# Keeping VectorE's own order with drains in place of a semaphore, in a sparse graph-attention layer

## The chip, the cores and the metric

One core of a Trainium2 chip runs the kernel. The metric is device microseconds of one execution, from the first to the last instruction with what lies around them; a median of runs is compared with a median of runs.

## The reference, cut to what matters

```python
def _L0_gnn_ref(x, adj, W, a):
    NEG_INF = -9000000000000000.0
    ALPHA = 0.2
    h = x @ W
    ...
    s_src = h @ a_src
    s_dst = h @ a_dst
    e = jax.nn.leaky_relu(s_src[:, None] + s_dst[None, :], negative_slope=ALPHA)
    e = jnp.where(adj > 0, e, jnp.float32(NEG_INF))
    attention = jax.nn.softmax(e, axis=1)
    h_prime = attention @ h
    return h_prime
...
h = jnp.maximum(_layernorm(x, axis=-1), 0.0)
x = x + _L0_gnn_ref(h, adj, L0_gnn_W, L0_gnn_a)
```

There are 8192 nodes with 128 features. `adj` is an 8192 x 8192 matrix of int32, 268 MB, in which about one entry in 2048 is set, so that a node has some four neighbours.

## The kernel before, in words

The order of every engine is written out by hand, in one block for each engine, with semaphores between them.

First, the start. SyncE loads `x` in five groups of tiles. For each group VectorE makes mean, variance and the reciprocal root (`statistics`: L529 to L550, a chain of small operations that need each other); ScalarE (L402) and GpSimd (L325) normalise, TensorE transposes and projects, and ScalarE brings the rows of `h` with both scores to SBUF (L417) and to a table in HBM. ScalarE's first five masks are placed between these steps.

Then 32 batches of two tiles of 128 nodes. A batch of `adj` comes in 8 units of 1 MB; the loads run one batch ahead and each waits until the mask of the unit that lay in its buffer is made. ScalarE turns a unit into a mask (L438). TensorE packs the mask, 16 columns to a word (L958, L960). VectorE takes the largest words of each row (`find_words`, L591 to L595), decodes them into at most 8 neighbours and some further ones (`decode`, L602 to L644), and writes their indices (L629). GpSimd gathers the neighbours' rows by them (L341). Two and three batches later VectorE forms the logits (`logits`, L699 to L709) and, behind ScalarE's exponential, the weighted sum (`weighted_sum`, L715 to L733: 16 operations of 128 x 128 in a batch); SyncE stores. Nodes with more than 8 neighbours are noted (`make_records`, `place_wide`, `note_unfit`) and summed apart in two groups (`wide_index`, `wide_logits`, `wide_sum`); the second of these, with GpSimd's scatter at L369, ends the kernel. A dense version behind a branch is not run with these inputs.

VectorE keeps its own order in this way: each operation whose result a later one of VectorE needs adds one to the semaphore `dve_step` (`done.add`), and `settled()` makes the next operation wait until the count so far is reached. Operations that signal another engine instead (L550, L629, L658, L676, L709 and the last L733) are not in the count. Such a wait rides on the next operation, or stands as an instruction of its own ahead of it where that operation has a second wait, and ahead of L550 too. [rows 9] shows the latter, where the sequencer's part is called DVEq.

Of the kernel before, what the change touches and what calls it, by code (L numbers as in the profile page):

```python
# [4 lines left out]
P = 128  # L5
N = 8192
F = 128
# [4 lines left out]
FOUR = 4  # L12
FOURS = TILES // FOUR
BATCH = 2
# [12 lines left out]
BIT_COLS = 512  # L27
BITS = N // BIT_COLS
# [48 lines left out]
def gat_kernel(nc, x, adj, W, a, out):  # L77
# [7 lines left out]
    with ctx:  # L85
# [111 lines left out]
        dve_step = sem("dve_step")  # L197
# [301 lines left out]
        def _(dve):  # L499
            done = Count(dve_step)  # L500

            def settled():

                dve.wait_ge(dve_step, done.value())
# [3 lines left out]
            done.add(v.memset(ones[:], 1.0))  # L508
            done.add(v.memset(ones_b[:], 1.0))
            done.add(v.memset(zeros[:], 0.0))  # L510
            done.add(v.memset(wide_base[:], 1.0))
            done.add(v.memset(node_base[:], 0.0))
            done.add(v.memset(unfit_all[:], 0.0))
            done.add(v.memset(unfit[:], 0.0))
            done.add(v.memset(minus_half[:], -0.5))
            dve.wait_ge(iotas, 6)
            done.add(v.tensor_scalar(ident[:], diff, 0.0, None, ALU.is_equal))
            done.add(v.tensor_scalar(before[:], diff, 0.0, None, ALU.is_gt))
            done.add(v.tensor_copy(column_1[:], column))
# [4 lines left out]
            def statistics(k):  # L524
# [3 lines left out]
                for t in range(lo, hi):  # L528
                    done.add(v.bn_stats(stats[:, t - lo], x_all[:, t, :]))  # L529
                settled()  # L530
                for t in range(lo, hi):
                    done.add(v.bn_aggr(mv_all[:, t, :], stats[:, t - lo]))  # L532
                settled()
                done.add(v.tensor_scalar(var_e[:, lo:hi], mv_all[:, lo:hi, 1], EPS, None, ALU.add))
# [3 lines left out]
                done.add(v.tensor_scalar(square.bitcast(i32), var_e[:, lo:hi].bitcast(i32), 1, None, ALU.arith_shift_right))  # L538
                settled()
                done.add(v.tensor_scalar(rstd[:, lo:hi].bitcast(i32), square.bitcast(i32), -1.0, float(MAGIC),  # L540
                                         ALU.mult, ALU.add))
                for _ in range(NEWTON_STEPS):
                    settled()
                    done.add(v.tensor_tensor(square, rstd[:, lo:hi], rstd[:, lo:hi], ALU.mult))
                    settled()
                    done.add(v.scalar_tensor_tensor(factor, square, -0.5, var_e[:, lo:hi], ALU.mult, ALU.mult))
                    settled()
                    done.add(v.scalar_tensor_tensor(rstd[:, lo:hi], factor, 1.5, rstd[:, lo:hi], ALU.add, ALU.mult))
# [9 lines left out]
            for c in range(BITS):  # L558
                done.add(v.tensor_scalar(bit_ident[:, c], ident[:], float(1 << c) / 2, None, ALU.mult))

            done.add(v.tensor_scalar(key_tmp, key_parts[:, 0], ident[:, 0:1], 1.0 / BIT_COLS, ALU.mult, ALU.mult))
            settled()
            done.add(v.tensor_scalar(rest[:, 0], key_parts[:, 1], ident[:, 1:2], 256.0 / BIT_COLS, ALU.mult, ALU.mult))
            settled()
            done.add(v.tensor_tensor(key_tmp, key_tmp, rest[:, 0], ALU.add))
            settled()
            done.add(v.tensor_scalar(fence[:], ident[:, 2:3], -0.5, None, ALU.mult))
# [4 lines left out]
            done.add(v.tensor_reduce(r_sum[:], r_sums[:], AX.X, ALU.add))  # L573
# [9 lines left out]
            done.add(v.memset(w_gathered[:], 0.0))  # L583
# [4 lines left out]
            def find_words(i, b):  # L588
                bank = banks[:, WORD_BANKS[i % 2][b]]
                dve.wait_ge(part_packed, i * UNITS + PARTS * (b + 1))  # L590
                done.add(v.max(words[:, b, 0:8], bank))  # L591
                settled()
                v.match_replace(rest[:, b], words[:, b, 0:8], bank, -float(1 << BITS)).then_inc(words_read, 1)  # L593
                dve.wait_ge(words_read, i * BATCH + b + 1)
                done.add(v.max(words[:, b, 8:16], rest[:, b]))  # L595

            def decode(par, lo=0, hi=BATCH):
# [3 lines left out]
                done.add(v.tensor_scalar(wi[0][:, B], words[:, B], float(BIT_COLS), None, ALU.mult))  # L602
                settled()
                done.add(v.tensor_scalar(wi[1][:, B], wi[0][:, B], BIT_COLS - 1, None, ALU.bitwise_and))
                done.add(v.tensor_scalar(wi[2][:, B], wi[0][:, B], 9, None, ALU.arith_shift_right))
                settled()
                done.add(v.tensor_scalar(wf[0][:, B], wi[2][:, B], float(1 << (BITS - 1)), None, ALU.add))
                settled()

                done.add(v.tensor_scalar(wi[0][:, B], wf[0][:, B].bitcast(i32), 23, None, ALU.logical_shift_right))  # L610
                done.add(v.tensor_scalar(top_bit[:, B], wf[0][:, B].bitcast(i32), 0x7F800000, None, ALU.bitwise_and))
                settled()
                done.add(v.scalar_tensor_tensor(cand[:, B, 0:WIDE], wi[0][:, B], float(BIT_COLS), wi[1][:, B], ALU.mult, ALU.add))
                done.add(v.tensor_tensor(wf[1][:, B], wf[0][:, B], top_bit[:, B].bitcast(f32), ALU.subtract))
                settled()

                done.add(v.tensor_scalar(wi[2][:, B], wf[1][:, B].bitcast(i32), 23, None, ALU.logical_shift_right))
                done.add(v.tensor_scalar(top_bit[:, B], wf[1][:, B].bitcast(i32), 0x7F800000, None, ALU.bitwise_and))
                settled()
                done.add(v.scalar_tensor_tensor(cand[:, B, WIDE:], wi[2][:, B], float(BIT_COLS), wi[1][:, B], ALU.mult, ALU.add))  # L620
                done.add(v.tensor_tensor(wf[2][:, B], wf[1][:, B], top_bit[:, B].bitcast(f32), ALU.subtract))
                settled()
                for b in range(lo, hi):
                    done.add(v.max(top[:, b, 0:8], cand[:, b]))
                settled()
                done.add(v.tensor_scalar(skip[:, B], top[:, B, 0:SLOTS], float(EXP_BIAS), SKIP, ALU.is_lt, ALU.mult))
                done.add(v.tensor_scalar(valid[:, par, B], top[:, B, 0:SLOTS], float(EXP_BIAS), None, ALU.is_ge))
# [3 lines left out]
                done.add(v.tensor_scalar(masked[:, par, B], valid[:, par, B], 1.0, MASKED, ALU.subtract, ALU.mult))  # L631

                done.add(v.tensor_reduce(unfit[:, 0, B], wf[2][:, B], AX.X, ALU.max))
                done.add(v.tensor_copy(unfit[:, 1, B], wf[0][:, B, WIDE - 1]))

                done.add(v.tensor_scalar(cand_half[:, B], cand[:, B], float(EXP_BIAS), 0.5, ALU.is_ge, ALU.subtract))
                settled()
                done.add(v.tensor_reduce(unfit[:, 2, B], cand_half[:, B], AX.X, ALU.add))

                for b in range(lo, hi):  # L640
                    done.add(v.match_replace(cand[:, b], top[:, b, 0:8], cand[:, b], 0.0))
                settled()
                for b in range(lo, hi):
                    done.add(v.max(top[:, b, 8:16], cand[:, b]))  # L644
# [3 lines left out]
            def make_records(i):  # L648
# [4 lines left out]
                done.add(v.tensor_copy(rec[:, ring, :, 0:MORE], top[:, :, SLOTS:]))  # L653
                done.add(v.tensor_copy(rec[:, ring, :, REC_S], sd_all[:, i * BATCH:(i + 1) * BATCH, 0]))
                done.add(v.tensor_scalar(rec[:, ring, :, REC_NODE], node0[:], float(i // 2 * FOUR * P + i % 2 * BATCH), None, ALU.add))
# [5 lines left out]
            def place_wide(i):  # L661

                par = i % BUFS
                dve.wait_ge(wide_flagged, i + 1)
# [3 lines left out]
                done.add(v.scalar_tensor_tensor(pos[:], banks[:, 2, 0:BATCH], wide_base[:, 0:1], is_wide[:, par], ALU.add, ALU.mult))  # L668
                settled()
                done.add(v.tensor_tensor(wide_base[:], wide_base[:], banks[:, 2, BATCH:BATCH + 1], ALU.add))  # L670
                done.add(v.tensor_scalar(unfit[:, 3], pos[:], float(P), None, ALU.subtract))
# [6 lines left out]
                if i % GROUP_BATCHES == GROUP_BATCHES - 1:  # L678
                    settled()
                    done.add(v.memset(wide_base[:], 1.0))  # L680

            def note_unfit():
                settled()
                done.add(v.tensor_reduce(unfit_top[:], unfit[:], AX.XY, ALU.max))
                settled()
                done.add(v.tensor_tensor(unfit_all[:], unfit_all[:], unfit_top[:], ALU.max))

            def logits(i, lo=0, hi=BATCH):
# [9 lines left out]
                done.add(v.tensor_tensor(e[:, B], d, s, ALU.add))  # L699
                settled()  # L700
                done.add(v.scalar_tensor_tensor(e2[:, two, B], e[:, B], ALPHA, e[:, B], ALU.mult, ALU.max))
                settled()
                done.add(v.tensor_tensor(e[:, B], e2[:, two, B], valid[:, par, B], ALU.mult))
                settled()
                done.add(v.tensor_tensor(e[:, B], e[:, B], masked[:, par, B], ALU.add))
                settled()
                done.add(v.tensor_reduce(max_sum[:, par, B, 0], e[:, B], AX.X, ALU.max))
# [4 lines left out]
            def weighted_sum(i, lo=0, hi=BATCH):  # L712
                par, B, two = i % BUFS, slice(lo, hi), i % 2
                dve.wait_ge(exp_ready, i + 1 + (lo if i == LAST else 0))
                done.add(v.tensor_tensor(weight[:, B], prob[:, two, B], valid[:, par, B], ALU.mult))  # L715
# [370 lines left out]
```

## Time and profile before

| | |
|---|---|
| median of 3 runs | 870.17 us (867.32 to 871.35) |
| profiled execution | 869.91 us, span 868.1 us |
| busy share of the span | PE 63%, DVE 69%, ACT 63%, POOL 64% |
| DMA | 345 GB/s in the mean, 365 GB/s of HBM traffic over the span |
| the chain that ended last | DMA 75%, ACT 10%, DVE 9% |

DVE is VectorE, ACT ScalarE, POOL GpSimd, PE TensorE and PEld its weight load, SP SyncE. Busy shares are means over stages that differ: no engine is near full over the whole span, and what ends a wait has to be read stage by stage.

### The profile page before, as it was taken

To read this page: it belongs to the slowest core of one execution; us is meant where nothing else is said; L and a number is where in the kernel's file an instruction comes from. 1 tells how busy PE (TensorE), PEld (TensorE's weight loads), DVE (VectorE), ACT (ScalarE), POOL (GpSimd) and SP (SyncE) were. 2 spreads that over 40 slices of the span, in tenths; PEclk is the share of its full clock that TensorE was granted. 3 is DMA by queue.
4 is the path that set the end of the run, shared out by engine and by line. 5 is a ranking of instruction groups with operands and counts; after the bars stand their busy time and mean duration, and the time that the engine had idled before them with its cause. 6 is when DMAs were issued, how large, how long until landed. Compare 5 with 4: busy or idle time off the path is not lost.

```text
span 868.1 us, 8881 instructions
## 1 busy us (share of the span) xinstructions
PE 549.2 (63%) x1847; PEld 240.2 (28%) x1847; DVE 597.5 (69%) x2790; ACT 546.7 (63%) x374; POOL 559.8 (64%) x575
## 2 busy tenths in 40 slices
PE   4786665776657666666788367665676656676231
PEld 3651211332222222223333032222232212232231
DVE  7826554777774777747777667767786755778983
ACT  4999765766747676557767566675667656676000
POOL 3726777776674766764776657777666757667760
PEclk9899655656756666556555665766556555656555
DMA  8999999999999999999999999999999999994110
GB/s 333 420 349 409 398 342 358 400 399 402 403 300 411 400 402 400 318 382 409 401 401 394 300 388 393 394 398 307 362 365 397 382 331 356 365 399 155 35 27 5
DMA packets 63409, 299.22 MB, mean 345 GB/s; under 512 B 15071, under 2 KB 22116, under 8 KB 30586
## 3 DMA queue, kind: packets, MB, share of 16 engines
q1 hardware_dynamic: 43786, 276.84, 84.0%
q0 software_dynamic: 17024, 17.48, 6.9%
q10 hardware_dynamic: 2544, 4.33, 1.3%
q8 instruction: 15, 0.25, 0.1%
q14 instruction: 40, 0.33, 0.1%
HBM read 307.97 MB, written 8.59 MB: 365 GB/s over the span
## 4 chain that ended last, share of the span: by engine, by line
DMA 75%; ACT 10%; DVE 9%; issue 2%; PE 2%; POOLq 0%; ACTq 0%; DVEq 0%
DMA adj_buf<-in_adj 74%; ACT mask_buf L438 8%; DVE x_all L733 3%; PE banks L960 1%; ACT work L402 1%; PE banks L929 1%; DVE stats L529 1%; DMA x_all<-in_x 0%; ACT gathered L417 0%; ACT work L412 0%; PE banks L919 0%; DVE x_all L729 0%; DVE mv_all L532 0%; DVE rest L593 0%; DVE words L595 0%
## 5 line engine op out<-in xcount | busy, mean ns | idle before, releaser
L341 POOL DMA_INDIRECT gathered<-table,index x512 | 510.4, 997 | 251.2 <-issue 174.9
L438 ACT ACTIVATE mask_buf<-adj_buf,minus_half 128x2048 bf16<-128x2048 int32 x256 | 510.9, 2001 | 244.8 <-DMA adj_buf<-in_adj 242.4
L960 PE MATMUL banks<-mask_buf,bit_ident 128*128 128x512 bf16 x1024 | 417.9, 556 | 158.1 <-ACT mask_buf L438 157.1
L960 PEld LDWEIGHTS banks<-mask_buf,bit_ident 128*128 128x128 bf16 x1024 | 105.8, 124 | 380.1 <-ACT mask_buf L438 235.6
L591 DVE MAX8 words<-banks 128x8 f32<-128x512 f32 x64 | 44.5, 696 | 192.8 <-PE banks L960 192.8
L733 DVE SCALAR_TENSOR_TENSOR x_all<-gathered,weight,x_all 128x128 f32<-128x128 f32 x512 | 158.2, 349 | 9.3
L958 PE MATMUL banks<-key_rows,ones_b 3*128 3x512 bf16 x64 | 33.2, 518 | 84.0 <-ACT mask_buf L438 83.5
L999 PE MATMUL banks<-x_all,one_hot 128*128 128x128 f32 x128 | 40.7, 417 | 13.8 <-DVE x_all L733 13.8
L595 DVE MAX8 words<-rest 128x8 f32<-128x512 f32 x64 | 44.5, 695 | 2.2
L593 DVE MATCH_REPLACE8 rest<-words,banks 128x512 f32<-128x512 f32 x64 | 43.5, 680 | 0.0
L958 PEld LDWEIGHTS banks<-key_rows,ones_b 3*128 3x128 bf16 x64 | 6.1, 96 | 130.7 <-ACT mask_buf L438 129.7
L325 POOL TENSOR_SCALAR work<-x_all,mv_all,rstd 128x128 f32<-128x128 f32 x32 | 27.2, 860 | 21.2 <-DVE nbias L550 13.7
L999 PEld LDWEIGHTS banks<-x_all,one_hot 128*128 128x128 f32 x128 | 33.6, 296 | 21.6 <-DVE x_all L733 13.9
L986 PEld LDWEIGHTS banks<-rec,one_hot 128*128 128x128 f32 x128 | 32.2, 312 | 16.5 <-issue 7.6
L1000 PEld LDWEIGHTS banks<-max_sum,one_hot 128*128 128x128 f32 x128 | 30.5, 293 | 0.0
L986 PE MATMUL banks<-rec,one_hot 128*128 128x12 f32 x128 | 26.3, 320 | 6.5 <-DVE one_hot L676 6.5
L1000 PE MATMUL banks<-max_sum,one_hot 128*128 128x2 f32 x128 | 24.6, 262 | 0.0
L929 PE MATMUL banks<-w_ext,work 128*128 128x130 f32 x128 | 23.4, 342 | 0.0
L452 ACT ACTIVATE prob<-e 128x16 f32<-128x16 f32 x31 | 6.2, 200 | 25.5 <-DVE e L709 25.5
L919 PE MATMUL banks<-ident,work 128*128 128x128 f32 x64 | 13.5, 349 | 12.8 <-ACT work L402 9.1
L929 PEld LDWEIGHTS banks<-w_ext,work 128*128 128x128 f32 x128 | 21.3, 251 | 1.2 <-ACT work L412 0.9
L358 POOL DMA_INDIRECT w_gathered<-table,w_index x16 | 15.9, 997 | 5.8 <-issue 4.6
(144 smaller groups left out, 483.7 us busy)
## 6 DMA issues: line engine op xcount, KB each, us to landing
adj_buf<-in_adj SPq DMA_DIRECT2D x250, 1024.0 KB, 21.4
gathered<-table,index POOLq DMA_INDIRECT x512, 5.7
adj_buf<-in_adj SPq DMA_DIRECT2D x6, 960.0 KB
table<-gathered ACTq DMA_DIRECT2D x4, 1040.0 KB, 10.0
out<-x_all SPq DMA_DIRECT2D x31, 128.0 KB
x_all<-in_x SPq DMA_DIRECT2D x3, 1024.0 KB, 10.8
x_all<-in_x SPq DMA_DIRECT2D x2, 512.0 KB, 5.1
adj_buf<-in_adj SPq DMA_DIRECT2D x6, 64.0 KB
```

The lines of the kernel that those rows point to most:

```text
L341: nc.gpsimd.indirect_dma_start(g_view[buf][:, b, k, :], None, table, bass.IndirectOffsetOnAxis(index[:, buf, b, k:k + 1], 0), bounds_check ...
L438: nc.scalar.activation(mask_buf[:, u], adj_buf[:, u], ACT.Sign, bias=minus_half[:]).then_inc(mask_ready, 1)
L591: done.add(v.max(words[:, b, 0:8], bank))
L593: v.match_replace(rest[:, b], words[:, b, 0:8], bank, -float(1 << BITS)).then_inc(words_read, 1)
L595: done.add(v.max(words[:, b, 8:16], rest[:, b]))
L733: ins = v.scalar_tensor_tensor(at[b], g_view[par][:, b, k, 0:F], weight[:, b, k:k + 1], at[b], ALU.mult, ALU.add)
L929: ins = mm(banks[:, 2 + 2 * par + b // 2, at:at + ROW], relu_t[par][:, b], w_ext[:], start=True, stop=True)
L958: mm(bank, ones_b[0:3, :], key_rows[0:3, :], start=True, stop=False)
L960: ins = mm(bank, bit_ident[:, h * PART_BITS + c], mask_buf[:, u, c * BIT_COLS:(c + 1) * BIT_COLS], start=False, stop=(h == PARTS - 1 and c ...
L986: ins = mm(banks[:, 3, 0:REC], one_hot[:, i % BUFS, b], rec[:, i % BUFS, b], start=False, stop=False)
L999: mm(banks[:, bank, 0:F], one_hot[:, i % BUFS, b], x_all[:, i * BATCH + b, :], start=False, stop=False)
L1000: ins = mm(banks[:, bank, F:SUMS], one_hot[:, i % BUFS, b], max_sum[:, i % BUFS, b], start=False, stop=False)
```

## The change

The semaphore `dve_step` goes away. No operation of VectorE adds to it, and `settled()` issues a drain, an instruction that lets the engine finish all that it was given before the next instruction is handed to it. Three waits of VectorE for a semaphore that it had set itself (`mean_taken`, `words_read`, `records_read`) become calls of `settled()`, and one (`wide_flagged`) is dropped in front of such a call. Signals between engines stay, and no operation is moved. The same edit is made throughout VectorE's block; these are its kinds:

```diff
-        dve_step = sem("dve_step")
...
-            done = Count(dve_step)
-
             def settled():
 
-                dve.wait_ge(dve_step, done.value())
+                dve.drain()
...
-                    done.add(v.bn_stats(stats[:, t - lo], x_all[:, t, :]))
+                    v.bn_stats(stats[:, t - lo], x_all[:, t, :])
...
-            dve.wait_ge(mean_taken, 1)
+            settled()
...
-                done.add(v.max(words[:, b, 0:8], bank))
+                v.max(words[:, b, 0:8], bank)
                 settled()
                 v.match_replace(rest[:, b], words[:, b, 0:8], bank, -float(1 << BITS)).then_inc(words_read, 1)
-                dve.wait_ge(words_read, i * BATCH + b + 1)
-                done.add(v.max(words[:, b, 8:16], rest[:, b]))
+                settled()
+                v.max(words[:, b, 8:16], rest[:, b])
...
-                dve.wait_ge(wide_flagged, i + 1)
                 dve.wait_ge(prefix_ready, i + 1)
                 settled()
...
                         ins = v.scalar_tensor_tensor(at[b], g_view[par][:, b, k, 0:F], weight[:, b, k:k + 1], at[b],
                                                      ALU.mult, ALU.add)
-                        if k < SLOTS - 1 or b < hi - 1:
-                            done.add(ins)
                 ins.then_inc(out_ready, 1)
...
                 v.tensor_copy(w_rec[:], banks[:, 3, 0:REC]).then_inc(records_read, 1)
-                dve.wait_ge(records_read, g + 1)
...
+                settled()
```

## Rows read from the trace of the kernel before

**Rows 1.** The page: the chain that ended last, by engine.
```profile
DMA 75%; ACT 10%; DVE 9%; issue 2%; PE 2%; POOLq 0%; ACTq 0%; DVEq 0%
```
**Rows 2.** Waits: engine, line, whom it waited for; us, times, longest.
```profile
ACT mask_buf L438 <- DMA adj_buf<-in_adj: 242.4, 233, 4.5
...
DVE words L591 <- PE banks L960: 192.8, 35, 12.3
...
DVE w_score L774 <- PE banks L1006: 1.7, 1, 1.7
```
**Rows 3.** Busy us by stage: length, five engines, TensorE's clock, DMA share, GB/s.
```profile
200.00:700.00 500.00, 331.48 (x1051) 133.68 (x1052) 355.11 (x1617) 329.03 (x185) 336.67 (x338) 0.61 1.01 378
800.00:830.00 30.00, 9.94 (x39) 6.21 (x38) 27.49 (x134) 4.22 (x3) 22.98 (x24) 0.50 0.19 42
830.00:868.00 38.00, 8.39 (x37) 7.92 (x37) 22.45 (x99) 0.94 (x4) 10.94 (x11) 0.50 0.05 12
```
**Rows 4.** The chain behind the last load: start, us, what.
```profile
783.38 0.71 DVE words L591
```
**Rows 5.** The chain at the end: VectorE's last instruction.
```profile
856.94 0.30 DVE w_x L804
```
**Rows 6.** Timelines of VectorE and ScalarE at 22 us: start, us, instruction.
```profile
22.20 0.17 DVE L550 SCALAR_TENSOR_TENSOR nbias<-mv_all,rstd 128x16 f32<-128x16 f32 x1
...
22.42 0.88 ACT L402 ACTIVATE work<-x_all,nbias,rstd 128x128 f32<-128x128 f32 x2
```
**Rows 7.** Two more windows, columns as in Rows 3, and ScalarE's masks by the timeline.
```profile
28.00:48.00 20.00, 14.05 (x89) 11.70 (x88) 12.61 (x74) 20.00 (x41) 14.21 (x16) 0.91 1.02 420
52.00:64.00 12.00, 11.34 (x64) 6.35 (x62) 3.98 (x9) 10.89 (x13) 0.29 (x1) 1.00 0.87 300
...
56.38 32.32 ACT L438 ACTIVATE mask_buf<-adj_buf,minus_half 128x2048 bf16<-128x2048 int32 x17 [0.46 <-ACT gathered L417]
```
**Rows 8.** VectorE by line (busy, mean ns, idle before) and its timeline.
```profile
L703 DVE TENSOR_TENSOR e<-e,valid 128x16 f32<-128x16 f32 (+1 forms) x33 | 5.7, 174 | 1.1
...
785.85 0.43 DVE L604 TENSOR_SCALAR wi<-wi 128x32 int32<-128x32 int32 x1
785.94 0.36 DVE L605 TENSOR_SCALAR wi<-wi 128x32 int32<-128x32 int32 x1
...
790.61 0.17 DVE L658 TENSOR_SCALAR is_wide<-top 128x2 bf16<-128x2 f32 x1
790.69 0.18 DVE L699 TENSOR_TENSOR e<-gathered,sd_all 128x16 f32<-128x16 f32 x1
```
**Rows 9.** The chain around L550, first group, and L550 by line.
```profile
9.66 0.03 issue
9.69 0.02 DVEq L504
9.71 0.04 issue
9.75 0.06 DVE nbias L550
...
9.86 0.49 DVE stats L529 x2
...
L550 DVE SCALAR_TENSOR_TENSOR nbias<-mv_all,rstd 128x16 f32<-128x16 f32 (+1 forms) x5 | 0.9, 172 | 0.5
```
**Rows 10.** VectorE's waits: the one for itself.
```profile
DVE w_gathered L583 <- DVE mean_h L578: 0.3, 1, 0.3
```
**Rows 11.** Last index, its logits and gathers by the timelines; the gathers' landing by the page.
```profile
819.32 0.17 DVE L629 SCALAR_TENSOR_TENSOR index<-top,skip 128x8 uint32<-128x8 f32 x1
...
843.78 0.16 DVE L699 TENSOR_TENSOR e<-gathered,sd_all 128x8 f32<-128x8 f32 x1
...
820.81 1.00 POOL L341 DMA_INDIRECT gathered<-table,index  x1 [0.30 <-issue]
...
gathered<-table,index POOLq DMA_INDIRECT x512, 5.7
```

More of the change, by code:

```diff
@@ L499, in _ @@
         def _(dve):
-            done = Count(dve_step)
             def settled():
-                dve.wait_ge(dve_step, done.value())
+                dve.drain()
             v = nc.vector
[L508 to L515, printed above, removed]
+            v.memset(ones[:], 1.0)
+            v.memset(ones_b[:], 1.0)
+            v.memset(zeros[:], 0.0)
+            v.memset(wide_base[:], 1.0)
+            v.memset(node_base[:], 0.0)
+            v.memset(unfit_all[:], 0.0)
+            v.memset(unfit[:], 0.0)
+            v.memset(minus_half[:], -0.5)
             dve.wait_ge(iotas, 6)
-            done.add(v.tensor_scalar(ident[:], diff, 0.0, None, ALU.is_equal))
-            done.add(v.tensor_scalar(before[:], diff, 0.0, None, ALU.is_gt))
-            done.add(v.tensor_copy(column_1[:], column))
+            v.tensor_scalar(ident[:], diff, 0.0, None, ALU.is_equal)
+            v.tensor_scalar(before[:], diff, 0.0, None, ALU.is_gt)
+            v.tensor_copy(column_1[:], column)
             settled()
@@ L572, in _ @@
             dve.wait_ge(relu_ready, FOURS)
-            done.add(v.tensor_reduce(r_sum[:], r_sums[:], AX.X, ALU.add))
+            v.tensor_reduce(r_sum[:], r_sums[:], AX.X, ALU.add)
             settled()
@@ L598, in decode @@
             def decode(par, lo=0, hi=BATCH):
                 B = slice(lo, hi)
-                done.add(v.tensor_scalar(wi[0][:, B], words[:, B], float(BIT_COLS), None, ALU.mult))
+                v.tensor_scalar(wi[0][:, B], words[:, B], float(BIT_COLS), None, ALU.mult)
                 settled()
-                done.add(v.tensor_scalar(wi[1][:, B], wi[0][:, B], BIT_COLS - 1, None, ALU.bitwise_and))
-                done.add(v.tensor_scalar(wi[2][:, B], wi[0][:, B], 9, None, ALU.arith_shift_right))
+                v.tensor_scalar(wi[1][:, B], wi[0][:, B], BIT_COLS - 1, None, ALU.bitwise_and)
@@ L615, in decode @@
+                v.tensor_tensor(wf[1][:, B], wf[0][:, B], top_bit[:, B].bitcast(f32), ALU.subtract)
                 settled()
-                done.add(v.tensor_scalar(wi[2][:, B], wf[1][:, B].bitcast(i32), 23, None, ALU.logical_shift_right))
-                done.add(v.tensor_scalar(top_bit[:, B], wf[1][:, B].bitcast(i32), 0x7F800000, None, ALU.bitwise_and))
+                v.tensor_scalar(wi[2][:, B], wf[1][:, B].bitcast(i32), 23, None, ALU.logical_shift_right)
+                v.tensor_scalar(top_bit[:, B], wf[1][:, B].bitcast(i32), 0x7F800000, None, ALU.bitwise_and)
@@ L628, in decode @@
+                v.tensor_scalar(valid[:, par, B], top[:, B, 0:SLOTS], float(EXP_BIAS), None, ALU.is_ge)
                 settled()
@@ L630, in decode @@
                                        ALU.add, ALU.add).then_inc(index_ready, 1)
[L631 to L636, printed above, removed]
+                v.tensor_scalar(masked[:, par, B], valid[:, par, B], 1.0, MASKED, ALU.subtract, ALU.mult)
+                v.tensor_reduce(unfit[:, 0, B], wf[2][:, B], AX.X, ALU.max)
+                v.tensor_copy(unfit[:, 1, B], wf[0][:, B, WIDE - 1])
+                v.tensor_scalar(cand_half[:, B], cand[:, B], float(EXP_BIAS), 0.5, ALU.is_ge, ALU.subtract)
                 settled()
-                done.add(v.tensor_reduce(unfit[:, 2, B], cand_half[:, B], AX.X, ALU.add))
+                v.tensor_reduce(unfit[:, 2, B], cand_half[:, B], AX.X, ALU.add)
                 for b in range(lo, hi):
-                    done.add(v.match_replace(cand[:, b], top[:, b, 0:8], cand[:, b], 0.0))
+                    v.match_replace(cand[:, b], top[:, b, 0:8], cand[:, b], 0.0)
                 settled()
                 for b in range(lo, hi):
-                    done.add(v.max(top[:, b, 8:16], cand[:, b]))
+                    v.max(top[:, b, 8:16], cand[:, b])
                 settled()
@@ L679, in place_wide @@
                     settled()
-                    done.add(v.memset(wide_base[:], 1.0))
+                    v.memset(wide_base[:], 1.0)
             def note_unfit():
                 settled()
-                done.add(v.tensor_reduce(unfit_top[:], unfit[:], AX.XY, ALU.max))
+                v.tensor_reduce(unfit_top[:], unfit[:], AX.XY, ALU.max)
                 settled()
-                done.add(v.tensor_tensor(unfit_all[:], unfit_all[:], unfit_top[:], ALU.max))
+                v.tensor_tensor(unfit_all[:], unfit_all[:], unfit_top[:], ALU.max)
             def logits(i, lo=0, hi=BATCH):
@@ L698, in logits @@
                 settled()
-                done.add(v.tensor_tensor(e[:, B], d, s, ALU.add))
+                v.tensor_tensor(e[:, B], d, s, ALU.add)
                 settled()
-                done.add(v.scalar_tensor_tensor(e2[:, two, B], e[:, B], ALPHA, e[:, B], ALU.mult, ALU.max))
+                v.scalar_tensor_tensor(e2[:, two, B], e[:, B], ALPHA, e[:, B], ALU.mult, ALU.max)
                 settled()
-                done.add(v.tensor_tensor(e[:, B], e2[:, two, B], valid[:, par, B], ALU.mult))
+                v.tensor_tensor(e[:, B], e2[:, two, B], valid[:, par, B], ALU.mult)
                 settled()
-                done.add(v.tensor_tensor(e[:, B], e[:, B], masked[:, par, B], ALU.add))
+                v.tensor_tensor(e[:, B], e[:, B], masked[:, par, B], ALU.add)
                 settled()
-                done.add(v.tensor_reduce(max_sum[:, par, B, 0], e[:, B], AX.X, ALU.max))
+                v.tensor_reduce(max_sum[:, par, B, 0], e[:, B], AX.X, ALU.max)
                 settled()
@@ L714, in weighted_sum @@
                 dve.wait_ge(exp_ready, i + 1 + (lo if i == LAST else 0))
-                done.add(v.tensor_tensor(weight[:, B], prob[:, two, B], valid[:, par, B], ALU.mult))
+                v.tensor_tensor(weight[:, B], prob[:, two, B], valid[:, par, B], ALU.mult)
                 settled()
                 l4 = max_sum[:, par, B, 1]
-                done.add(v.tensor_reduce(l4, weight[:, B], AX.X, ALU.add))
+                v.tensor_reduce(l4, weight[:, B], AX.X, ALU.add)
                 settled()
-                done.add(v.tensor_scalar(alone[:, B], l4, 0.5, None, ALU.is_lt))
-                done.add(v.tensor_scalar(m4[:, B], l4, 0.5, None, ALU.max))
+                v.tensor_scalar(alone[:, B], l4, 0.5, None, ALU.is_lt)
+                v.tensor_scalar(m4[:, B], l4, 0.5, None, ALU.max)
                 settled()
-                done.add(v.reciprocal(r4[:, B], m4[:, B]))
+                v.reciprocal(r4[:, B], m4[:, B])
                 settled()
-                done.add(v.tensor_tensor(weight[:, B], weight[:, B], r4[:, B].unsqueeze(2).to_broadcast([P, hi - lo, SLOTS]), ALU.mult))
+                v.tensor_tensor(weight[:, B], weight[:, B], r4[:, B].unsqueeze(2).to_broadcast([P, hi - lo, SLOTS]), ALU.mult)
                 at = [x_all[:, i * BATCH + b, :] for b in range(BATCH)]
                 for b in range(lo, hi):
-                    done.add(v.scalar_tensor_tensor(at[b], mean_h[:], alone[:, b:b + 1], at[b], ALU.mult, ALU.add))
+                    v.scalar_tensor_tensor(at[b], mean_h[:], alone[:, b:b + 1], at[b], ALU.mult, ALU.add)
                 for k in range(SLOTS):
@@ L784, in wide_sum @@
                 settled()
[L785 removed]
+                v.tensor_tensor(w_prob[:, MORE:MORE + 1], w_prob[:, MORE:MORE + 1], sums[:, F + 1:F + 2], ALU.mult)
                 settled()
[L787 removed]
+                v.tensor_reduce(w_m[:, 1:2], w_prob[:], AX.X, ALU.add)
                 settled()
[L790 removed]
+                v.tensor_scalar(w_m[:, 0:1], w_m[:, 1:2], 0.5, None, ALU.max)
                 settled()
[L792 removed]
+                v.reciprocal(w_m[:, 1:2], w_m[:, 0:1])
                 settled()
[L794 removed]
+                v.tensor_scalar(w_prob[:], w_prob[:], w_m[:, 1:2], None, ALU.mult)
                 settled()
[L797 removed]
+                v.tensor_scalar(w_first[:], w_first[:], w_prob[:, MORE:MORE + 1], None, ALU.mult)
                 for k in range(0, MORE, 2):
@@ L800, in wide_sum @@
                     for j, part in ((k, w_x), (k + 1, w_first)):
-                        done.add(v.scalar_tensor_tensor(part[:], w_gathered[:, j, 0:F], w_prob[:, j:j + 1], part[:],
-                                                        ALU.mult, ALU.add))
+                        v.scalar_tensor_tensor(part[:], w_gathered[:, j, 0:F], w_prob[:, j:j + 1], part[:],
+                                               ALU.mult, ALU.add)
                 settled()
```

89 lines of the change are left out of this document (41 added, 48 removed).

## The prediction

> **What bounds the kernel now.** I read the page's chain first, then the waits, then the busy time by stage, then the chain and the timelines piece by piece. The chain that ends last is three quarters the transfer of the adjacency matrix [rows 1]. In the middle the loads set the pace: ScalarE's masks wait 242.4 us for the loads, and VectorE waits 192.8 us at L591 for words that TensorE packs from those masks [rows 2]; in the code each load in turn waits for a mask to free its buffer (L260). The windows say the same: from 200 to 700 us the DMA engines are full (share 1.01) while VectorE is busy for 355 of 500 us; after 800 us the DMA share is 0.19 and then 0.05, and VectorE is busy for 27.5 of 30 us [rows 3]. So there are three stages, and VectorE's order costs something different in each.
>
> The end belongs to VectorE. Behind the last load that counts, its mask and its matmuls, the chain comes to L591 at 783.38 [rows 4] and leaves VectorE no more but for short answers of other engines. From there VectorE runs to the end of L804 at 857.24 [rows 5], held for long only by TensorE at L774, for 1.7 us [rows 2]; a scatter by GpSimd and its landing close the span.
>
> The start belongs partly to VectorE too. The third group's nbias ends at 22.37 and ScalarE starts the normalisation that needs it at 22.42, straight behind a mask [rows 6]. ScalarE is then busy without a pause from 28 to 48 us (20.00 of 20), and the masks start in one run at 56.38; between 52 and 64 us the DMA share falls to 0.87 and the rate to 300 GB/s, as too few buffers are free [rows 7]. What delays ScalarE here delays the loads.
>
> **What one drain costs.** Now an instruction that depends on its predecessor waits for `dve_step`. Nearly always that wait rides on the instruction itself: L703 has 1.1 us of idle time over 33 instructions, 0.033 us each, and an instruction that does not wait (L605) has none: at 785.94 it starts 0.09 us after L604, which runs for another 0.34 us [rows 8]. So VectorE has the following instruction in hand before the predecessor ends, and a signal costs 0.033 us.
>
> A drain is an instruction of its own that has to end before the next one is handed to the engine. The trace shows one place where that happens: ahead of L550 the built program holds the wait as an instruction by itself. There the chain shows, behind the end of L548 at 9.66, 0.03 us for the signal, 0.02 us of the sequencer (DVEq) and 0.04 us until L550 starts: 0.09 to 0.10 us in all, and 0.5 us over five instructions by the groups [rows 9].
>
> That is the nearest row to a drain, and I take its 0.10 us as the gap behind an instruction followed by a drain. The lower bound of a drain that works this way is 0.06 (0.02 + 0.04, if the engine's emptiness is known at once and no signal travels). The outer bounds are 0.00 (the engine is seen empty before the signal would come, and the next instruction is there at once) and 0.28, the longest time that VectorE waits for itself, between L578 and L583 [rows 10].
>
> The Trainium skill says the same of the two paths (Perfetto Trace Analysis, "Per-instruction lifecycle"): an instruction of the engine waits in a hardware queue while the sequencer goes on, and one that the sequencer executes alone, DRAIN among them, ends before the next is decoded. The Trainium skill also speaks against a cost (VectorE: DVE Perf Modes, "The DRAIN you can't avoid"): behind every operation the pipe is flushed anyway, and semaphores cost nothing; by that rule the time would stay where it is. The first half of it is not what L604 and L605 show.
>
> **The change, part by part.** Nothing is reordered: VectorE's 2,662 operations stand in the same order. Every operation loses its increment of `dve_step`; the trace gives that no price, as an instruction with an increment lets its successor start at once. Removed are also 110 waits that stood as instructions of their own; where they are satisfied early they are passed while the engine works. 1,442 drains are added, one for each call of `settled`.
>
> End, from 783.38 on, counted in the code. Behind L591 of batch 30's second tile: the words 3, `decode` 12, `make_records` 1, `logits` 6, `place_wide` 2, `note_unfit` 2, `weighted_sum` 12, 38 together. For the last batch's first tile: 3 + 12 + 6 + 12 + 2 + 2 = 37. From its second tile to the end: 3 + 12 + 1 + 12 + 3 + 2 + 1 + 6 + 4 (`wide_index`) + 12 + 36 (two tiles) + 7 (`wide_logits`) + 11 (`wide_sum`) = 110. That is 185 drains at 184 places. At 170 of them the gap grows from 0.033 to 0.10: 170 x 0.067 = 11.4 us. At 12 places (L699, L668, L684 and their like) `settled` waits today for an older operation only, and the next starts before the previous ends: L699 at 790.69 while L658 runs to 790.78 [rows 8]; a drain waits for everything. The overlap is 0.05 to 0.09 there, 0.08 in the mean, so these cost 0.18 each, 2.1 us. At L774 and L785 another engine ends the wait and the drain is covered. Sum: 13.5 us.
>
> Start, to the third nbias: 44 drains. Three stand ahead of L550, where the 0.10 is paid today; two ahead of L529 lose an overlap of 0.06 [rows 9] and cost 0.16 each; 39 cost 0.067: 2.6 + 0.3 = 2.9 us. ScalarE has 0.04 us to spare at 22.42 and none for 20 us behind it, so the masks and then the loads start 2.9 us later. The fourth and fifth groups are needed later than they are ready and their drains are hidden.
>
> Middle: 40 drains a batch, three of them with an overlap: 37 x 0.067 + 3 x 0.18 = 3.0 us. A batch's cover is VectorE's wait at L591, 192.8 / 32 = 6.0 us [rows 2]. So nothing; without the cover it would be 31 x 3.0 = 93 us. Behind VectorE stands GpSimd, whose gathers of the last batch start later: the last index comes 87 drains after 783.38, some 6.6 us later than 819.49, so about 826, instead of a queue that is free at 820.81; eight gathers, each 1.00 us behind 0.30 of issue, end at 836.5, and with 5.7 us to landing they are there at 842 [rows 11]. L699 of the last tile, at 843.78 today [rows 11], stands behind 150 of the 185 drains and moves to about 855. Hidden. The wide gathers hang on VectorE at both ends, and their cover grows with the drains between.
>
> Sum: 869.9 (the profiled execution; span 868.1 and 1.8 around it) + 13.5 + 2.9 = 886.3 us. The profiled execution lies 0.3 us under the median of 870.17, so the sum holds for that too. With 0.06 instead of 0.10 the end is 170 x 0.027 + 12 x 0.14 = 6.2, the start 1.3, together 877.4. With 0.15 they are 22.6 and 5.1, together 897.6. Each 0.01 us of the drain is worth 2.2 us.
>
> **The rivals.**
> A, no difference: the drain's gap is between 0.008 and 0.047. For it: the signal's trip falls away. Against it: 0.06 us of L550's gap are no trip. At 0.033 the overlaps alone remain: 12 x 0.11 = 1.3, so 871.2. The Trainium skill's rule of the flush (VectorE: DVE Perf Modes, "The DRAIN you can't avoid") ends here as well.
> B, faster: the engine is seen empty sooner than a signal comes, and the next operation is already decoded. Then the 0.033 of the end's 170 places goes away (5.6 us), less 0.9 for the overlaps, and 1.4 at the start: 863.8. It decides from a gap under 0.008. For it speaks only that L605 needs no time behind L604.
> C, a long drain, over 0.15: it empties more than the last write, or the instruction behind it is fetched only then. From 0.18 on a batch's 40 drains cost more than the 6.0 us of cover, and VectorE becomes the bound of the middle. At 0.28 a batch loses 10.1 - 6.0 = 4.1 us, 30 batches 124, the end 46, the start 11: 1,051 us. Against it: nothing in the trace between dependent operations is that long except L578 to L583, and a MEMSET is what starts there.
>
> **How the numbers follow.** Forecast with a gap from 0.047 to 0.15: 0.66 (its own range 874 to 898). A 0.15, B 0.05, C 0.14. 0.5% is 4.4 us, about what a measurement of this kernel can tell from no change. Faster is B, 0.05; same is A, 0.15; slower is the forecast and C, 0.80. The range goes from 870, inside A, to 901, a drain of 0.165: B, a third of A and two thirds of C are left out.
>
> **What the new profile would show.** Right: the gap behind dependent operations is near 0.10 (L703 some 3.3 us idle over 33, not 1.1); operations that overlap without a drain still do (L605); the stretch from the last L591 that waited for TensorE to L804, now 73.9 us, grows by 13 to 14; L591's waits shrink by about 93 us in sum; the first run of masks starts near 59.3. Wrong: an unchanged gap (A, B); waits at L591 that vanish, with DMA shares under 0.95 in the middle (C); masks that start at 56.4 in spite of later statistics (the start's term); or an operation's own time that changes when it no longer signals.

## The result, and the profile after

The kernel with drains takes 892.8 us (median of 8 runs, 890.71 to 895.05) beside 870.08 us (8 runs, 867.32 to 871.72) on the same chip: 1.0268 times as long, 95% interval 1.0249 to 1.0288. The prediction said 886.3 us and slower. The time lies inside its range, but one of its three stages is wrong and another mis-sized, with opposite signs, so that the nearness is in part luck.

The profiled execution took 900.47 us, 7.7 us above the median of its kernel (that of before lay on its median), so what it shows of the middle is too large; the runs below give the sizes. Lines of the new kernel stand three to six lower than before: L591 is now L588, L593 is L590, L604/L605 are L601/L602, L658 is L655, L699 is L695, L703 is L699, L733 is L729, L804 is L798. `settled` is L501.

The page, its queue of instruction fetches (packets, MB, share) and its chain by engine [rows 1]; the kernel before has `q14 instruction: 40, 0.33, 0.1%` and 8881 instructions on its page:

```profile
span 898.7 us, 10213 instructions
...
q14 instruction: 51, 0.42, 0.1%
...
DMA 74%; ACT 10%; DVE 7%; issue 3%; DVEq 2%; PE 2%; POOLq 0%; ACTq 0%
```

**One drain.** The chain among the first statistics, and VectorE's timeline and groups behind the last load (start, us, instruction; for the groups busy, mean ns | idle before):

```profile
8.93 0.17 DVE newton L541
9.09 0.03 DVEq L501
9.12 0.04 issue
9.16 0.17 DVE newton L543
...
807.58 0.18 DVE L601 TENSOR_SCALAR wi<-wi 128x32 int32<-128x32 int32 x1
807.67 0.17 DVE L602 TENSOR_SCALAR wi<-wi 128x32 int32<-128x32 int32 x1
807.92 0.35 DVE L604 TENSOR_SCALAR wf<-wi 128x32 f32<-128x32 int32 x1
...
812.90 0.17 DVE L655 TENSOR_SCALAR is_wide<-top 128x2 bf16<-128x2 f32 x1
813.16 0.18 DVE L695 TENSOR_TENSOR e<-gathered,sd_all 128x16 f32<-128x16 f32 x1
...
L601 DVE TENSOR_SCALAR wi<-wi 128x32 int32<-128x32 int32 (+1 forms) x33 | 6.6, 201 | 2.5
L699 DVE TENSOR_TENSOR e<-e,valid 128x16 f32<-128x16 f32 (+1 forms) x33 | 5.8, 175 | 2.8 <-issue 0.4
```

Between an operation's end and the next one's start lie 0.03 us of the drain and 0.04 us of issue, 0.07 us; by L601's group 2.5 / 33 = 0.076 us, where a signal took 0.033 [rows 8]. L602 still starts 0.09 us behind L601, as no drain stands between them. L695 starts 0.09 us behind the end of L655; before, it started 0.09 us ahead of it [rows 8].

**The end** [rows 4, 5]: the first row is the chain's, the second the timeline's. From 804.92 to 887.79 are 82.9 us, before 73.9.

```profile
804.92 0.70 DVE words L588
...
887.50 0.29 DVE L798 TENSOR_TENSOR w_x<-w_x,w_first 128x128 f32<-128x128 f32 x1
```

**The start** [rows 6, 7]: ScalarE's timeline now shows a wait of 0.70 us for the third nbias, the normalisation behind it starts 1.9 us later (24.29 against 22.42), and the run of masks 2.5 us later (58.87 against 56.38).

```profile
24.29 0.88 ACT L401 ACTIVATE work<-x_all,nbias,rstd 128x128 f32<-128x128 f32 x2 [0.70 <-DVE nbias L547]
...
58.87 32.29 ACT L437 ACTIVATE mask_buf<-adj_buf,minus_half 128x2048 bf16<-128x2048 int32 x17 [0.46 <-ACT gathered L416]
```

**The middle** [rows 2, 3]: waits (us, times, longest) and the window from 200 to 700 us.

```profile
ACT mask_buf L437 <- DMA adj_buf<-in_adj: 259.9, 231, 4.8
...
DVE words L588 <- PE banks L954: 147.2, 33, 11.3
...
200.00:700.00 500.00, 320.93 (x1024) 129.52 (x1024) 347.93 (x1570) 319.38 (x181) 330.90 (x328) 0.61 1.00 368
```

VectorE still waits for TensorE at L588, 147.2 / 32 = 4.6 us a batch in the mean: it is not the bound. But the masks wait 17.5 us longer for loads, and the loads bring 368 GB/s where they brought 378. Behind the last load the chain arrives 21.5 us later (804.92 against 783.38), of which the start explains 2.5. That loss in the middle was not in the prediction, and the experiments are about it.

### The profile page after: what moved, and what is told of

It reads as the page before. It is cut to its first block, busy times and chain, and to the rows that moved or that the text cites. A ratio compares the mean times of both kernels' runs of the same rounds, so it can differ in the third digit from the quotient of the medians.

```text
span 898.7 us, 10213 instructions
## 1 busy us (share of the span) xinstructions
PE 540.9 (60%) x1847; PEld 235.3 (26%) x1847; DVE 603.5 (67%) x2790; ACT 546.8 (61%) x374; POOL 566.8 (63%) x575
## 4 chain that ended last, share of the span: by engine, by line
DMA 74%; ACT 10%; DVE 7%; issue 3%; DVEq 2%; PE 2%; POOLq 0%; ACTq 0%
DMA adj_buf<-in_adj 74%; ACT mask_buf L437 8%; DVEq L501 2%; DVE x_all L729 2%; PE banks L954 1%; ACT work L401 1%; DVE stats L526 1%; PE banks L923 1%; DMA x_all<-in_x 0%; ACT gathered L416 0%; PE banks L913 0%; ACT work L411 0%; DVE mv_all L529 0%; DVE words L592 0%; DVE newton L541 0%
## 5 line engine op out<-in xcount | busy, mean ns | idle before, releaser
L340 POOL DMA_INDIRECT gathered<-table,index x512 | 517.7, 1011 | 266.9 <-issue 176.5
L954 PE MATMUL banks<-mask_buf,bit_ident 128*128 128x512 bf16 x1024 | 411.6, 548 | 178.7 <-ACT mask_buf L437 178.1
L729 DVE SCALAR_TENSOR_TENSOR x_all<-gathered,weight,x_all 128x128 f32<-128x128 f32 x512 | 158.0, 348 | 20.7 <-issue 1.3
L588 DVE MAX8 words<-banks 128x8 f32<-128x512 f32 x64 | 44.5, 695 | 147.5 <-PE banks L954 147.2
L590 DVE MATCH_REPLACE8 rest<-words,banks 128x512 f32<-128x512 f32 x64 | 43.6, 681 | 0.3 <-issue 0.3
L994 PE MATMUL banks<-max_sum,one_hot 128*128 128x2 f32 x128 | 24.2, 259 | 0.0
L913 PE MATMUL banks<-ident,work 128*128 128x128 f32 x64 | 13.4, 347 | 16.1 <-ACT work L401 11.5
```

Of the source, the lines that this page charges most:

```text
L340: nc.gpsimd.indirect_dma_start(g_view[buf][:, b, k, :], None, table, bass.IndirectOffsetOnAxis(index[:, buf, b, k:k + 1], 0), bounds_check ...
L729: ins = v.scalar_tensor_tensor(at[b], g_view[par][:, b, k, 0:F], weight[:, b, k:k + 1], at[b], ALU.mult, ALU.add)
L954: ins = mm(bank, bit_ident[:, h * PART_BITS + c], mask_buf[:, u, c * BIT_COLS:(c + 1) * BIT_COLS], start=False, stop=(h == PARTS - 1 and c ...
L994: ins = mm(banks[:, bank, F:SUMS], one_hot[:, i % BUFS, b], max_sum[:, i % BUFS, b], start=False, stop=False)
```

## The experiments

Each is compared with the kernel before on the same chip (870.01 us beside E1 to E4, 869.77 beside E5 to E8, 870.46 beside E9 to E11, 869.42 beside E12).

### E1 to E3: drains in one stage alone

`settled` drains in one stage and waits for the signal in the others; the switch itself is one drain.

```diff
 def settled():
-    dve.drain()
+    if draining[0]:
+        dve.drain()
+    else:
+        dve.wait_ge(dve_step, done.value())
...
+    use_drains(start)           # ahead of the statistics, off behind them
...
 for i in range(LAST):
+    use_drains(middle if i < LAST - 1 else end)
```

> Drains from batch 30 on only; the start and batches 0 to 29 keep the signals. A gap of 0.07 to 0.075 us behind each drained operation, as the profile of the change shows, against 0.033: some 183 drains give 172 x 0.04 + 12 x 0.15 + three or four pauses of 0.4 us at the sequencer, 9 to 10 us, so 879 to 880. If the whole loss of 22.7 us belonged to the end: 893.

> Drains in batches 0 to 29 only; the start and the end keep the signals. If the middle is covered, as the prediction has it: 870, within 2 us. If the drains of the middle slow the loads, what start and end leave over of the 22.7 us must be found here: 10 to 12 us, so about 881, with the loads' rate between 200 and 700 us under that of the kernel before (378 GB/s).

> Drains in the statistics of the start only. If ScalarE's masks carry the delay to the loads: the run of masks starts at 58.9 instead of 56.4 and the time is 872 to 873. If the loads make up for it: 870. If a shifted start also changes how the middle's loads fall: some other amount, up to 881.

End alone: 877.88 us, ratio 1.0093 (1.0062 to 1.0124), +7.9 us. Middle alone: 883.34 us, 1.0166 (1.0134 to 1.0199), +13.3. Start alone: 873.06 us, 1.0041 (1.0021 to 1.0062), +3.05. The sum, 24.2, is near the change's 22.7. So the middle, costed at nothing, is the largest part. Its profile, window and fetches:

```profile
200.00:700.00 500.00, 327.67 (x1035) 133.64 (x1034) 351.36 (x1590) 324.24 (x182) 334.37 (x331) 0.60 1.00 372
...
q14 instruction: 49, 0.40, 0.1%
```

### E4: later, with signals

```diff
 weighted_sum(i - SUM_LAG)
+if i < LAST - 1:
+    for _ in range(3):
+        settled()
+        for k in range(2):
+            done.add(v.scalar_tensor_tensor(extra[:, k], mean_h[:], 0.5, extra[:, k], ALU.mult, ALU.add))
```

> No drain: the kernel before, with six more operations of 128 x 128 on a scratch tile at the end of each batch from 3 to 29, which make VectorE some 2.0 us later in every batch, as the drains do. If lateness of VectorE is what slows the loads in the middle: about 880. If the drains or the longer stream of instructions do it and lateness is covered by the wait at L591: 870, with L591's waits lower by some 50 us. The scratch tile takes no part in the result.

873.33 us, 1.0029 (0.9998 to 1.006): +3.3 us, not clear of nothing. The added operations take 37 us off VectorE's waits at L591 in sum, E2's drains 54 (192.8 us before, 155.4 and 138.9 with them). So lateness of some 70% of E2's costs a quarter of its loss by the median, and by the interval at most 5.2 us.

### E5 to E7: what the middle's instructions are

E5 has signals and a one-column memset at each of the 40 places of a batch where the change has a drain (1,173 memsets; 1,146 instructions more, as 27 waits of their own go). E6 has signals and 40 drains in a row ahead of L591 of a batch's second tile, where VectorE waits anyway (1,160 more). E7 has signals and, at each place, waits for signals that came long before; the built program has one instruction more there (1,173 in all).

```diff
 def settled():                                  # E5, in the middle only
     dve.wait_ge(dve_step, done.value())
+    done.add(v.memset(extra[:], 0.0))
...
 bank = banks[:, WORD_BANKS[i % 2][b]]           # E6, in find_words
+if b == 1 and 1 <= i < LAST - 1:
+    for _ in range(40):
+        dve.drain()
...
 def settled():                                  # E7, in the middle only
+    dve.wait_ge(keys_made, 1)
+    dve.wait_ge(w_ready, 1)
     dve.wait_ge(dve_step, done.value())
```

> No drain: the kernel before, with a one-column memset of a scratch tile, waiting for the signals so far, at each of the 40 places of batches 0 to 29 where the change has a drain. It makes the same operations late by about the same 0.05 us and lengthens the stream of instructions by as much (1,173), but the sequencer is never held up. If the middle's loss comes of lateness at these very places or of a longer stream: 880 to 884. If it comes of the sequencer being held: 870 to 873.

> The kernel before with its signals, and 40 drains in a row ahead of L591 of the second tile in batches 1 to 29, where VectorE waits 3 to 5 us for TensorE in most batches. As many drains and as long a stream as in the change, but in the cover. If drains by themselves, their number or their instruction fetches, slow the loads: about 881. If only lateness in the chain of dependent operations does: 870 to 872. The row of 40 also prices a drain of an empty engine.

> The kernel before with one more instruction at each of the 40 places of batches 0 to 29: a wait of its own for two semaphores that were reached long ago. The stream of instructions grows by 1,173 and nothing is held. If the longer stream's fetches cost the middle its 13 us: about 883. If not: 870.

E5: 882.92 us, 1.0145 (1.0111 to 1.0179), +13.2. E6: 881.43, 1.013 (1.0102 to 1.0158), +11.7. E7: 881.47, 1.0141 (1.0112 to 1.017), +11.7. Memsets, drains in cover and satisfied waits cost what E2's drains cost (13.3), within the intervals. VectorE's waits for TensorE in E5, E6 and E7, and E7's group of L604 (L621 there):

```profile
DVE words L606 <- PE banks L977: 193.6, 35, 12.9
...
DVE words L594 <- PE banks L963: 204.3, 35, 13.1
...
DVE words L608 <- PE banks L979: 86.8, 28, 9.2
...
L621 DVE TENSOR_SCALAR wi<-wi 128x32 int32<-128x32 int32 (+1 forms) x33 | 7.5, 227 | 4.1
```

E7 was meant to hold nothing, but its waits do hold VectorE: 4.1 / 33 = 0.12 us behind a dependent operation, more than a drain's 0.076, and the wait for TensorE shrinks from 192.8 to 86.8 us. E5 and E6 leave that wait about as long as it was and lose as much. So neither a drain's hold on the engine nor a later VectorE is the cause; what the four have in common is a longer stream of instructions on VectorE, by 1,087 (E2, where 88 waits of their own go) to 1,173. E7's window and fetches, columns as above:

```profile
200.00:700.00 500.00, 329.17 (x1036) 132.57 (x1034) 347.14 (x1592) 324.27 (x182) 332.81 (x332) 0.60 1.00 372
...
q14 instruction: 49, 0.40, 0.1%
```

Nine more packets and 0.07 MB for 1,173 instructions (some 60 bytes each): q14 carries the instructions.

### E8: about half of them

```diff
 for i in range(LAST):
     for b in range(BATCH):
         find_words(i, b)
     settled()
     decode(i % BUFS)
+    use_drains(i < LAST - 1)
     make_records(i)
```

> Drains in batches 0 to 29 as in e2, but from make_records on only (23 of the 40 in a batch); find_words and decode keep the signals, so the index for GpSimd and the release of TensorE's banks come as before. If the index or the release is what slows the loads: 870 to 872. If the loss goes with the number of drains: 23/40 of 13.3 us, about 878.

875.93 us, 1.0069 (1.0046 to 1.0091): +6.2 us for 23 of a batch's 40 drains, where the share of E2 would be 13.3 x 23 / 40 = 7.6. The program has 636 more instructions and q14 five more packets (45). The loss goes about with the number, and the words and the index, which come with signals here, are not what it hangs on.

### E9: more instructions on SyncE

```diff
 sp.wait_ge(mask_ready, (i - 1) * UNITS + u + 1)
+for k in range(5 if i < LAST - 1 else 0):
+    sp.wait_ge(x_loaded[k], 16)
 load_unit(i, u)
```

> This kernel is the kernel before with five more waits on SyncE ahead of every load of batches 1 to 29, on signals that came long before (1,160 more instructions on an engine that has little else to do; the loads are issued some 20 us before they land, so that the issue itself has cover). E7 put as many satisfied waits on VectorE and lost 11.7 us. Theory (a longer instruction stream slows the loads, whichever engine it belongs to, because its instructions are fetched by the DMA engines that also bring the loads): about 882 us, q14 up from 40 packets by some 9. Rival (the loss needs VectorE: something in how its stream is fetched, or its later signals): 870 us, within 2.

871.49 us, 1.0017 (0.9997 to 1.0037): +1.0 us, and the rate stays where it was:

```profile
200.00:700.00 500.00, 317.36 (x1030) 129.21 (x1049) 354.29 (x1608) 328.58 (x184) 335.22 (x337) 0.62 1.01 378
...
q14 instruction: 45, 0.37, 0.1%
```

The built program has fewer instructions more than the expectation counted: three ahead of each load, 696 in all, not 1,160. So E9 is to be set beside E8, not E7: each has five more packets, on SyncE for 1.0 us (0.9997 to 1.0037), on VectorE for 6.2 us (1.0046 to 1.0091). At E7's price 696 instructions would be 6.9 us. The theory as I had put it fell: a longer stream is not dear on every engine.

### E10 and E11: no loads in two pieces

Both kernels send six of the loads in two pieces, 120 and 8 partitions. Here every load goes in one.

```diff
-TWO_PIECES = ((4, 4), (9, 4), (14, 4), (19, 4), (24, 4), (28, 4))
+TWO_PIECES = ()
```

> This kernel is the kernel before with the list of the six loads that go in two pieces (120 and 8 partitions) emptied; nothing else. 
> The kernel with drains, with the same list of loads in two pieces emptied. Theory (the lagging DMA engine is the bound of both kernels' loads, and drains add fetches to it): the distance to the kernel before without cuts stays near the 22.7 us of the change, so 893 us plus or minus whatever the cuts are worth there. Rival (without cuts the lagging engine is not the bound, so that fetches are hidden): the distance falls to the 11 us of start and end.

E10: 830.04 us (5 runs, 828.97 to 831.52), 0.9535 (0.9511 to 0.9559). That is 40 us faster than before, beyond what any of the theories gave it, and the fastest kernel here; the theory that the cuts take load off a lagging engine and so help fell. What the six cuts cost is 40 / 6 = 6.7 us each. The kernel before, and E10, in a stretch at the second cut:

```profile
240.00:256.00 16.00, 10.36 (x34) 5.27 (x34) 14.61 (x73) 6.97 (x5) 11.74 (x12) 0.50 1.03 267
```

```profile
240.00:256.00 16.00, 9.96 (x35) 4.11 (x35) 13.21 (x63) 10.61 (x6) 11.94 (x12) 0.71 1.02 401
```

The DMA engines are as busy in both; 267 GB/s against 401. Why a load in two pieces slows all packets for some 10 us is not shown.

E11, the drains without the cuts: 850.9 us, 0.9771 (0.9747 to 0.9796), 20.9 us above E10. So the drains cost nearly what they cost with the cuts, and the rival (that their middle would be hidden) fell. Of the 19.4 us between the two spans (849.1 and 829.7), 10.1 lie ahead of the word search of batch 30's second tile, the start of the end (755.26 against 745.20 in the chains), and 9.3 behind it.

### E12: E10 with the satisfied waits of E7

```diff
-TWO_PIECES = ((4, 4), (9, 4), (14, 4), (19, 4), (24, 4), (28, 4))
+TWO_PIECES = ()
...
 def settled():
+    dve.wait_ge(keys_made, 1)
+    dve.wait_ge(w_ready, 1)
     dve.wait_ge(dve_step, done.value())
```

> This kernel is e10 (no loads in two pieces, 830.04 us) with e7's one satisfied wait more at each of the 40 places a batch in the middle (1,173 more instructions on VectorE, no drain). E11, with drains all over, stands 20.9 us above e10, of which some 11 belong to start and end. Theory (the length of VectorE's stream costs the loads, through a DMA engine that falls behind the others and sets the rate once it is some 13 us behind): 837 to 842 us, q14 some 9 packets up from 39, the same rate as e10 (402 GB/s) until about 400 us and a lower one (near 380) at 600 to 700. Rival (without cuts the drains' own hold on the engine is what is left, and e7's loss came from how the longer stream meets the cuts): 830 to 832 us and 393 GB/s at 600 to 700. A third reading (each fetch costs at once, wherever it falls): some 840 us, but with the rate lower all along, from 100 us on.

840.19 us (6 runs, 839.04 to 842.15), 0.9662 (0.9634 to 0.969) of before, 10.15 us above E10 (11 us by the two ratios). Its waits, too, make VectorE late: it waits 45.8 us for TensorE in sum, in E10 152.4. But the loads are not held by that: between 400 and 740 us the chain of E12 holds loads and masks alone (the first line below), and from 100 to 740 us the masks wait 3.9 us for TensorE and 196.7 us for loads.

```profile
by line: DMA adj_buf<-in_adj 94.2%; ACT mask_buf L438 8.3%; issue 0.2%
```

Without the cuts the rate has no other dips, and one sees when it falls. Windows of 100 us, last column GB/s; first E10:

```profile
300.00:400.00 100.00, 67.58 (x208) 26.98 (x212) 69.67 (x312) 69.17 (x40) 69.03 (x70) 0.60 1.02 401
400.00:500.00 100.00, 68.98 (x232) 30.72 (x238) 71.28 (x328) 70.82 (x42) 65.33 (x66) 0.62 1.02 402
500.00:600.00 100.00, 64.67 (x221) 26.95 (x223) 81.57 (x382) 70.30 (x40) 75.26 (x76) 0.67 1.02 400
600.00:700.00 100.00, 66.40 (x208) 25.36 (x212) 73.67 (x324) 68.76 (x40) 75.58 (x76) 0.62 1.01 393
```

then E12:

```profile
300.00:400.00 100.00, 71.87 (x212) 28.13 (x211) 72.18 (x322) 68.48 (x38) 68.35 (x69) 0.57 1.02 401
400.00:500.00 100.00, 63.48 (x207) 26.09 (x206) 69.16 (x316) 69.16 (x40) 69.20 (x69) 0.62 1.01 395
500.00:600.00 100.00, 67.96 (x248) 26.89 (x246) 74.71 (x347) 69.55 (x40) 70.29 (x71) 0.69 1.01 387
600.00:700.00 100.00, 70.53 (x213) 26.33 (x213) 75.79 (x350) 68.15 (x39) 72.50 (x72) 0.59 1.01 382
```

Until 400 us the longer stream costs nothing of the rate; then it falls. The trace's records of landings fit that. Each load lands in 16 parts, as many as there are DMA engines by the page; the lag of the last part behind the fifteenth, in us, for loads that land near the time on the left:

| us | E10 | E11 | E12 |
|---|---|---|---|
| 200 to 217 | 2.7 | 4.5 | 3.8 |
| 304 to 307 | 5.4 | 7.3 | 7.4 |
| 401 to 407 | 8.8 | 11.0 | 12.3 |
| 495 to 499 | 9.4 | 13.4 | 13.7 |
| 593 to 599 | 11.1 | 14.8 | 13.5 |
| 690 to 694 | 13.8 | 14.7 | 14.5 |

One part comes ever later than the others, faster with the longer stream of VectorE, and where its lag has come to some 11 to 13 us the rate falls. A lag of 13 us is five of the 2.6 us that a load takes at 400 GB/s, and eight buffers hold the loads under way: I read it as one DMA engine that falls behind until the buffers tie the others to it. From there on whatever else that engine has to bring costs time. E9's lag, with the longer stream on SyncE, was no larger than that of the kernel before (mean of batches 4 to 26: 7.2 us, before 8.9, E7 10.6, the change 12.2).

## Why the prediction was partly right

**What bounds each stage**: right. The end and part of the start belong to VectorE, the middle to the loads, and VectorE is still held at L588 in most batches.

**One drain, 0.10 us**: mis-sized. It is 0.07 to 0.08, nearer to the lower bound of 0.06 than to the row from L550 that I took. That row held 0.03 us for a signal's trip; the drain shows 0.03 of its own and 0.04 of issue. A wait as an instruction of its own, which is what that row is, is in E7 dearer than a drain (0.12 us). Behind the drain the instruction is not yet in hand: this the Trainium skill states (Perfetto Trace Analysis, "Per-instruction lifecycle"), and the 0.04 us of issue agree. By the rule that the Trainium skill has against a cost (VectorE: DVE Perf Modes, "The DRAIN you can't avoid"), that the next operation waits for an empty pipe anyway, drains would have changed nothing; E1 measured 7.9 us. The same section of the Trainium skill lets an operation that is not held start earlier, and L602 does, 0.09 us behind the start of L601.

**End, 13.5 us**: 9.0 in the profile, 7.9 in E1. With 0.076 instead of 0.10 the sum's first term is 170 x 0.043 = 7.3 us. The second, 0.18 for each overlap lost, was right at L695 (0.09 us ahead of its predecessor's end before, 0.09 behind it now). Together 9.5. VectorE waits for no gather in this stretch, as predicted.

**Start, 2.9 us**: 2.5 in the profile, 3.05 in E3. The size came out, not the whole path: at the third nbias the delay is 1.9 us, and the rest arises behind it.

**Middle, nothing**: the step that failed. Its cover did hold what I gave it to hold: L588 waits 45.6 us less than L591 did, half of the 93 forecast, as the drain is shorter and the loads are slower. What I put at nothing, since I asked only whether VectorE has time, is that more instructions have to be brought (1,087 in E2, 1,173 in E7), by DMA engines in a stage that the loads bound: 13.3 us with drains, 11.7 with waits, 10.15 where no cuts disturb. The terms 2.9 + 0 + 13.5 should have been 3 + 13 + 8. The forecast of 886.3 came within 6.5 us by luck, since two errors partly cancelled.

The Trainium skill says that fetching is mostly hidden, since the sequencer takes instructions more slowly than they come (Runtime: NRT & Kernel Launch, "Instruction fetch mechanics"). In the kernel before VectorE itself hardly waits for it, as the rule says (two pauses of 0.2 us, last section); but E5 and E6 show a price that falls on the loads.

**Rivals.** A and B fell with the gap of 0.076. Of C, the long drain, only its aside that the instruction behind the drain may have to be fetched first came true, and small: last section.

**What stays open.** Shown is that a longer stream on VectorE slows the loads. That its packets go through the one DMA engine that lags is inferred from E7, E9 and E12; the trace doesn't name a packet's engine. Nor is the size settled: nine packets of 8 KB at 0.36 us (the packet records' mean) are 3.2 us of one engine, and the loss is 10 to 13. The lag prices them higher: from 105 to 403 us E10, E11 and E12 fetch 14, 17 and 18 packets of 8 KB on q14, and their lags grow by 7.8, 11.1 and 12.2 us. That is some 1.1 us for each packet more, by which estimate nine are about 10 us; why one costs three times its own record is open.

## What to carry to other kernels

An edit that adds instructions to an engine with time to spare is not free in a stage bound by transfers: count the instructions, look at the packets of the instruction queue, and measure the same number of empty ones, in cover (E6), before blaming what the instructions do. Look then at whether the empty ones hold the engine after all, as E7's did. A wait that rides on an instruction is cheaper than a drain of its own (0.033 against 0.076 us here), and it adds nothing to the stream; a wait of its own was the dearest (0.12). Where a list of special cases in a transfer has been tuned once, try the kernel without it: here it cost 40 us.

## What was not expected of the hardware

With drains VectorE has pauses of its own, of 0.2 to 0.4 us, ended by nothing that the profile shows; in the instruction order they stand at multiples of 128 apart, at some 60 bytes each about one of q14's packets of 8 KB. There are 22 of them in the trace after, 17 in that of E7, which has no drains but as many waits of their own, and two of 0.2 us in the one before (`DVE e L701 <- DVE e L699: 0.4, 2, 0.2`). Some of VectorE's waits after:

```profile
DVE x_all L729 <- issue: 1.3, 3, 0.4
...
DVE e L697 <- issue: 0.8, 2, 0.4
DVE max_sum L714 <- issue: 0.8, 2, 0.4
DVE rest L590 <- issue: 0.7, 2, 0.4
```

I read it so: where an instruction of the sequencer's own stands between operations, no operation is in hand that would cover the pause; that is not shown. And a load of 1 MB sent as 120 and 8 partitions in place of 128 brings the rate from 401 to 267 GB/s in the 16 us around it (E10).
